# The first stage and the attention of layer 1 put into one block, with head 0's levels first and the other heads' maxima beside round 0

## The chip, the cores and the metric

The kernel runs on one core of one Trainium2 chip. The metric is the device time of one execution in microseconds, as the median of several runs. A profile of one execution comes beside the runs; times inside it are counted from the start of its span.

## The reference

A two-layer graph attention network, then a small feed-forward part with three attention experts, each with a residual. Cut to what the change touches:

```python
x = x + gnn(layernorm(x), edges, ...)          # 1250 nodes of 768, 40000 edges
def gat_conv(x, edge_index, W, a_src, a_dst, bias, heads, out_ch, concat):
    xl = (x @ W).reshape(n, heads, out_ch)     # layer 1: 4 heads of 256; layer 2: 1 head of 768
    alpha_src, alpha_dst = einsum(xl, a_src), einsum(xl, a_dst)
    e = leaky_relu(alpha_src[src] + alpha_dst[dst], 0.2)
    m = segment_max(e, dst)                    # the largest score of each destination and head
    e = exp(e - m[dst]);  alpha = e / (segment_sum(e, dst)[dst] + 1e-16)
    return segment_sum(xl[src] * alpha, dst) + bias
h  = relu(layer_norm(gat_conv(x, layer 1))) + (x @ Wr1 + br1)
h  = layer_norm(gat_conv(h, layer 2)) + (h @ Wr2 + br2)
x  = x + ffn(layernorm(x))
```

## The kernel before, in words

Nodes are padded to 1280, ten blocks of 128. The edges are counted into a dense table (source block by source lane by destination), so that attention is dense: a weight is exp(score) times the count.

`prepare` is the first stage: counting the edges, the product x W1 and the skip x Wr1, the attention scores of each node, and for each destination and head the largest score. For the latter VectorE walks over the ten source blocks (`mask`, L509) and keeps a minimum for each head in `lowest_p`; TensorE then turns each head's ten blocks (L774, ten transposes to a head), and VectorE reduces them to a column (L586). Four small operations (L590 to L593) make from it two level columns for each destination block: `level[:, 0]` and `level[:, 1]`. A block of code ends there, its semaphores are cleared, and `attend_and_project` begins a new one.

`attend_and_project` is the attention of layer 1, the layer norm and the products of layer 2. It has 12 rounds, a round being one head for a window of four (in the last window two) destination blocks, and ten units to a round, one for each source block. For a unit VectorE makes the score (L999), ScalarE the exponential (L1049), VectorE the weight (L1008) and TensorE the product with `xl` (L1129: four matmuls, eight records), summed over the round. VectorE is two scores ahead of its weights (AHEAD), and there are six weight buffers, so that score n waits for unit n - 6 to be used. A score needs the two level rows of its window and head in every partition. For rounds 1 to 11 they are stored to memory as rows (L906) and loaded broadcast (L884); for round 0 VectorE makes a diagonal of the level columns (L1021), and TensorE spreads it with a product by ones (L1111, `first_level`). L1113 turns the level columns into rows for the store.

In the second part of the same function TensorE makes for each block b the weight products and then the skip products (L1301); VectorE makes the scores (L1193), closes the skip of block b - 1 (`close_skip`, L1211 and L1213: the product plus the residual, plus a row of shifts) and SP stores it (L1175). At the end VectorE's last `mask` (L1224) is followed by ten transposes on TensorE (L1325), by the last half of the skip products there, and by VectorE's reduce and levels for layer 2 (L1255 to L1259). SP waits for the last store, the block ends, and `attend_and_turn`, the attention of layer 2, begins with its own diagonal (L1579).

Each engine runs its instructions in the order in which the code stands, SP's and POOL's DMA queues too; engines wait for each other by semaphores. Two parts of one block are only a jump on an engine; the end of a block is a barrier of all engines.

## Time and profile before

| | |
|---|---|
| runs | 1251.88, 1255.00, 1255.17; median 1255.0 us |
| the profiled execution | 1253.69 us, its span 1251.9 us |
| TensorE busy (matmul) | 1155.6 us, 92% of the span |
| VectorE busy | 861.8 us, 69% |
| ScalarE busy | 498.2 us, 40% |
| mean granted clock of TensorE | 0.971 |

The clock is in parts of full speed: 1.00 is 2.4 GHz and 0.50 is 1.2 GHz. A matmul of fp32 operands stands in the records as two. PE is TensorE's matmul, PEld its weight load, DVE VectorE, ACT ScalarE, POOL GpSimd and SPq the queue of SyncE. A bracket at a row's end tells how long the engine was idle before it and what ended the idling.

### The profile page before, as it was taken

To read this page: it belongs to the slowest core of one execution; us is meant where nothing else is said; L and a number is where in the kernel's file an instruction comes from. 1 tells how busy PE (TensorE), PEld (TensorE's weight loads), DVE (VectorE), ACT (ScalarE), POOL (GpSimd) and SP (SyncE) were. 2 spreads that over 40 slices of the span, in tenths; PEclk is the share of its full clock that TensorE was granted. 3 is DMA by queue.
4 is the path that set the end of the run, shared out by engine and by line. 5 is a ranking of instruction groups with operands and counts; after the bars stand their busy time and mean duration, and the time that the engine had idled before them with its cause. 6 is when DMAs were issued, how large, how long until landed. Compare 5 with 4: busy or idle time off the path is not lost. (4 is left out here: it accounts for less than half of the span.)

```text
span 1251.9 us, 17603 instructions
## 1 busy us (share of the span) xinstructions
PE 1155.6 (92%) x6530; PEld 979.1 (78%) x6530; DVE 861.8 (69%) x1795; ACT 498.2 (40%) x911; POOL 185.9 (15%) x259
## 2 busy tenths in 40 slices
PE   2799999995999999999997999699999999999897
PEld 1466667763888888888885888589888988898797
DVE  7988887997899988676666699735543553355243
ACT  4778884231564464011133355423332242224110
POOL 4644442200000000000001132220120020003000
PEclk9799999997999999999997999989999999999899
DMA  7111111232641114212245122220020012003243
GB/s 246 44 64 47 59 66 47 88 149 90 214 136 59 51 46 139 80 64 79 82 135 205 34 76 77 73 92 1 17 98 5 5 47 68 1 14 106 63 156 123
DMA packets 52210, 101.58 MB, mean 81 GB/s; under 512 B 6472, under 2 KB 27052, under 8 KB 52126
## 3 DMA queue, kind: packets, MB, share of 16 engines
q1 hardware_dynamic: 47278, 95.37, 22.6%
q10 hardware_dynamic: 4608, 4.98, 1.1%
q8 instruction: 52, 0.85, 0.3%
q14 instruction: 32, 0.26, 0.1%
q0 software_dynamic: 240, 0.12, 0.1%
HBM read 70.88 MB, written 29.57 MB: 80 GB/s over the span
## 5 line engine op out<-in xcount | busy, mean ns | idle before, releaser
L1129 PE MATMUL banks_m<-xl,weight_m 128*128 128x257 f32 x800 | 177.1, 383 | 3.0 <-DVE weight_m L1008 3.0
L1129 PEld LDWEIGHTS banks_m<-xl,weight_m 128*128 128x128 f32 x800 | 152.2, 191 | 28.4 <-DVE weight_m L1008 6.6
L1728 PE MATMUL banks_x<-xl,part_high 128*128 128x512 f32 (+1 forms) x400 | 101.9, 347 | 4.9 <-DVE part_low L1533 4.9
L1049 ACT ACTIVATE weight_m<-weight_m,src_col 128x512 f32<-128x512 f32 (+1 forms) x120 | 77.0, 650 | 73.6 <-DVE weight_m L999 73.4
L741 PE MATMUL banks<-skips_high,xT 128*128 128x512 f32 x240 | 88.1, 416 | 0.0
L741 PE MATMUL banks<-weight_high,xT 128*128 128x512 f32 x240 | 87.4, 418 | 0.0
L1301 PE MATMUL banks_m<-skips_m,xT_m 128*128 128x512 f32 (+1 forms) x480 | 85.1, 336 | 0.0
L435 DVE TENSOR_SCALAR key_hot<-key_ids,key 128x360 bf16<-128x360 f16 x316 | 83.1, 324 | 0.3 <-DVE key L535 0.3
L1728 PEld LDWEIGHTS banks_x<-xl,part_high 128*128 128x128 f32 x400 | 70.6, 194 | 15.0 <-DVE part_low L1533 5.8
L1301 PEld LDWEIGHTS banks_m<-skips_m,xT_m 128*128 128x128 f32 x480 | 74.4, 190 | 9.4
L1301 PE MATMUL banks_m<-weight_high,xT_m 128*128 128x512 f32 (+1 forms) x320 | 81.0, 340 | 0.0
L689 PE MATMUL banks<-key_hot,lane_hot 128*128 128x360 bf16 x320 | 67.0, 336 | 13.9 <-DVE table L446 9.6
L616 ACT ACTIVATE distance<-lane_ids,minus_lane 128x128 bf16<-128x128 f16 x237 | 77.1, 389 | 4.4 <-PE banks L689 4.4
L999 DVE SCALAR_TENSOR_TENSOR weight_m<-level_m,src_col 128x512 f32<-128x512 f32 (+1 forms) x110 | 71.1, 647 | 8.3 <-PE banks_m L1129 7.6
L1987 PE MATMUL banks_x<-v,prob_T 128*128 128x256 f32 x495 | 67.6, 292 | 5.5 <-DVE prob_T L2197 4.6
L1008 DVE SCALAR_TENSOR_TENSOR weight_m<-weight_m,table 128x512 f32<-128x512 f32 (+1 forms) x120 | 71.2, 594 | 0.2 <-ACT weight_m L1049 0.2
L1987 PEld LDWEIGHTS banks_x<-v,prob_T 128*128 128x128 f32 x495 | 63.7, 199 | 8.6 <-DVE prob_T L2197 7.1
L1957 PE MATMUL banks_x<-w_v_high,tokens 128*128 128x256 f32 x360 | 69.2, 283 | 0.0
L1728 PE MATMUL banks_x<-xl,part_low 128*128 128x512 f32 x200 | 69.0, 345 | 0.0
L1970 PE MATMUL banks_x<-kT,qT 128*128 128x512 f32 (+3 forms) x324 | 66.8, 354 | 0.0
L342 POOL TENSOR_SCALAR lane_hot<-lane_ids,lane_f 128x128 bf16<-128x128 f16 x79 | 52.6, 669 | 84.8 <-PE banks L689 84.6
L689 PEld LDWEIGHTS banks<-key_hot,lane_hot 128*128 128x128 bf16 x320 | 26.4, 102 | 49.1 <-DVE table L446 24.1
(298 smaller groups left out, 2522.9 us busy)
## 6 DMA issues: line engine op xcount, KB each, us to landing
xl_rows<-xl_t SPq DMA_DIRECT2D x10, 514.0 KB, 3.5
xl<-xl_rows SPq DMA_DIRECT2D x4, 1285.0 KB, 7.6
skip<-out_p SPq DMA_DIRECT2D x10, 512.0 KB, 2.9
skip_t_m<-skip SPq DMA_DIRECT2D x10, 512.0 KB, 3.3
w_raw<-in_L_ffn_Wqk SPq DMA_DIRECT2D x6, 768.0 KB, 5.9
xt<-in_x SPq DMA_DIRECT2D x10, 384.0 KB, 3.9
out_m<-in_x SPq DMA_DIRECT2D x10, 384.0 KB, 3.0
skip<-out_m SPq DMA_DIRECT2D x10, 384.0 KB, 2.3
```

The source lines that it names most:

```text
L435: last = dve.tensor_scalar(key_hot[:, u, j, :], key_ids[:, :], key[:, g * GROUP + j:g * GROUP + j + 1], None, ALU.is_equal)
L616: last = act.activation(distance[:, u, j, :], lane_ids[:, :], ACT.Square, bias=minus_lane[:, g * GROUP + j:g * GROUP + j + 1])
L689: last = pe.matmul(of[:, 0:KEYS], lane_hot[:, u, j, :], key_hot[:, u, j, :], start=j == 0, stop=j == GROUP - 1)
L741: last = pe.matmul(to[:, at:at + BANK], left[:, k, :], right[:, k, at:at + BANK], start=(of is w_parts and k == 0 and i == 0), stop=(k == ...
L999: dve.scalar_tensor_tensor(out=weight[n % WEIGHTS][:, 0:wide], in0=level[r % 2][:, 0, 0:wide] if r else first_level[0], scalar=src_col[:, ...
L1008: dve.scalar_tensor_tensor(out=weight[n % WEIGHTS][:, 0:wide], in0=weight[n % WEIGHTS][:, 0:wide], scalar=1.0, in1=table[:, s, first * P:f ...
L1049: act.activation(weight[n % WEIGHTS][:, 0:wide], weight[n % WEIGHTS][:, 0:wide], ACT.Exp, bias=src_col[:, s, head, 1:2]).then_inc(exp_read ...
L1129: last = pe.matmul(sums[r % 2][:, k, 0:HID + 1], weight[n % WEIGHTS][:, k * P:(k + 1) * P], xl[:, head, s, :] if r else xl_0[:, s, :], sta ...
L1301: last = pe.matmul(to[:, n:n + wide], left[:, k, :], right[:, k, n:n + wide], start=(k == 0 and i == 0), stop=(k == HKT - 1 and i == 2))
L1728: last = pe.matmul(sums[r % 2][:, k, bank, 0:columns], of[:, k * P:(k + 1) * P], to[:, s, at:at + columns], start=(s == 0 and i == 0), sto ...
L1957: last = pe.matmul(ps_v[b % 2], left[:, k, b * P:(b + 1) * P], right[2][:, k, :], start=(k == 0 and j == 0), stop=(k == KT - 1 and j == 2))
L1987: last = pe.matmul(ps_y[:, 0:HD], left[:, s, :], right[:, s, :], start=(s == 0 and j == 0), stop=(s == i and j == 2))
```

## The change

The two blocks of code become one. `prepare` no longer ends with the transposes, the reduces and the levels; it returns them as functions (`turn_lowest`, `reduce_lowest`, `levels_of`), which `attend_and_project` calls at places of its own. Head 0's level columns are made alone and spread at once. Head 3's transposes stand on TensorE between units 0 and 1 (TURN_LAST = 1), and its reduce, with the levels of heads 1 to 3, on VectorE in front of score 3. The transposes of all levels move from before unit 0 to before unit 3 (TURN_LEVELS = 3). Both level rows of round 0 are copied to SBUF by ScalarE. SP no longer waits for the stores of `prepare` at the end of a block but before the store of the levels; the first load of `xl` stands before that.

In the second part of `attend_and_project` the shift row is added to the residual first (`add_shift`), and the product last; SP doesn't wait for the last skip store at the block's end but before it loads the skip again in `attend_and_turn`, which for that uses other columns of `h` for its ones and diagonal.

```diff
+        def turn_lowest(pe, h):
+            pe.wait_ge(masked, (NB - 1) * HEADS + h + 1)
+            if h == 0:
+                pe.wait_ge(product_free, NB)
+            elif h == 1:
+                pe.wait_ge(skip_ready, NB)
+            else:
+                pe.wait_ge(reduced, h)
+            for b in range(NB):
+                last = pe.transpose(turn[h][:, b * P:(b + 1) * P], lowest[:, h, b * P:(b + 1) * P], ident[:, :])
+            last.then_inc(low_turned, 1)
+
+        def reduce_lowest(dve, h):
+            dve.wait_ge(low_turned, h + 1)
+            dve.tensor_reduce(cols[:, 0, h, :], turn[h].rearrange("p (b s) -> p b s", b=NB), axis=AX.X, op=ALU.min
+                              ).then_inc(reduced, 1)
+            dve.wait_ge(reduced, h + 1)
+
+        def levels_of(dve, first, end, link, ready):
+            least, score = cols[:, 0, first:end, :], cols[:, 1, first:end, :]
+            to = dst_col[:, :, first:end].rearrange("p b h -> p h b")
+            link(dve.tensor_tensor(score, to, least, ALU.subtract))
+            link(dve.scalar_tensor_tensor(out=score, in0=score, scalar=SLOPE, in1=score, op0=ALU.mult, op1=ALU.max))
+            dve.tensor_tensor(level[:, 0, first:end, :], to, score, ALU.subtract).then_inc(ready, 1)
+            dve.scalar_tensor_tensor(out=level[:, 1, first:end, :], in0=to, scalar=SLOPE, in1=score, op0=ALU.mult,
+                                     op1=ALU.subtract).then_inc(ready, 1)
...
             load_xl(1)
+            for of, count in stored_all:
+                sp.wait_ge(of, count)
             sp.wait_ge(level_moved, 1)
...
                 if t == NB // 2:
-                    sp.wait_ge(scored, t)
+
+                    sp.wait_ge(lowest_turned, HEADS)
                     load_xl(2)
...
-            act.wait_ge(spread, 1)
-            act.activation(level[0][:, 1, :], first_level[1], ACT.Copy).then_inc(first_level_ready, 1)
+            for i, k in enumerate((1, 0)):
+                act.wait_ge(spread, i + 1)
+                act.activation(level[0][:, k, :], first_level[k], ACT.Copy).then_inc(first_level_ready, 1)
             exponential(0)
-            act.wait_ge(level_turned, 1)
-            act.activation(level_T, ps_l[0:LEVELS, 0:P], ACT.Copy).then_inc(level_moved, 1)
             for t in range(UNITS + TAKE):
+                if t == TURN_LEVELS:
+                    act.wait_ge(level_turned, 1)
+                    act.activation(level_T, ps_l[0:LEVELS, 0:P], ACT.Copy).then_inc(level_moved, 1)
...
-            sp.wait_ge(skip_out, 16 * NB)
...
+            def add_shift(b):
+
+                if b == 0:
+                    dve.wait_ge(row_ready, 1)
+                dve.wait_ge(res_in[b % 2], 16 * (b // 2 + 1))
+                dve.tensor_tensor(out[b % 2][:, :], out[b % 2][:, :], shift_row[:, :], ALU.add).then_inc(shift_added, 1)
+
             def close_skip(b):
                 dve.wait_ge(skipped, b + 1)
-                dve.wait_ge(res_in[b % 2], 16 * (b // 2 + 1))
-                if b == 0:
-                    dve.wait_ge(row_ready, 1)
-                dve.tensor_tensor(out[b % 2][:, :], ps_s[:, 0:F2], out[b % 2][:, :], ALU.add).then_inc(summed, 1)
-                dve.wait_ge(summed, b + 1)
-                dve.tensor_tensor(out[b % 2][:, :], out[b % 2][:, :], shift_row[:, :], ALU.add).then_inc(skip_ready, 1)
+                dve.wait_ge(shift_added, b + 1)
+                dve.tensor_tensor(out[b % 2][:, :], ps_s[:, 0:F2], out[b % 2][:, :], ALU.add).then_inc(skip_ready, 1)
...
                 scores(b)
+                if b == NB - 1:
+                    add_shift(b)
                 if b == NB - 1:
                     mask(NB - 1)
...
-                    pe.wait_ge(summed, b)
+                    pe.wait_ge(skip_ready, b)
```

How the order of instructions changes is best seen on three pieces. (The line numbers of the changed kernel are others; x40 are forty of the same, and L1129 stands four times in a unit.) First TensorE, from the transposes of the four heads to the units, before:

```order
L774 MATMUL banks<-ident,lowest_p 128x128 x40
L216 UNCONDITIONAL_BRANCH
L1106 UNCONDITIONAL_BRANCH
L1111 MATMUL banks_m<-h_m 128x512 x2
L1113 MATMUL banks_m<-ident,level 80x128
L1129 MATMUL banks_m<-xl,weight_m 128x257 x380
```

And the same place of TensorE in the changed kernel:

```order
L759 MATMUL banks<-ident,lowest_p 128x128 x20
L1134 MATMUL banks<-h_m 128x512 x2
L759 MATMUL banks<-ident,lowest_p 128x128 x10
L1159 MATMUL banks<-xl,weight_m 128x257 x4
L759 MATMUL banks<-ident,lowest_p 128x128 x10
L1159 MATMUL banks<-xl,weight_m 128x257 x8
L1145 MATMUL banks<-ident,level 80x128
L1159 MATMUL banks<-xl,weight_m 128x257 x368
```

The spreading (L1111, now L1134) went ahead of head 2's transposes, and head 3's stand between units 0 and 1; the transposes of all levels (L1113, now L1145) moved behind unit 2. Now VectorE at the same place, from the four reduces to the first weight, before:

```order
L586 TENSOR_REDUCE cols_p<-banks 128x10 x4
L590 TENSOR_TENSOR cols_p<-dst_col,cols_p 128x40
L591 SCALAR_TENSOR_TENSOR cols_p<-cols_p 128x40
L592 TENSOR_TENSOR level<-dst_col,cols_p 128x40
L593 SCALAR_TENSOR_TENSOR level<-dst_col,cols_p 128x40
L216 UNCONDITIONAL_BRANCH
L986 UNCONDITIONAL_BRANCH
L1021 TENSOR_TENSOR h_m<-ident,level 128x1024
L999 SCALAR_TENSOR_TENSOR weight_m<-banks_m,src_col,level_m 128x512 x3
L1008 SCALAR_TENSOR_TENSOR weight_m<-weight_m,table 128x512
```

And in the changed kernel, where head 0's reduce and the first three of its four small operations stand ahead of these rows:

```order
L774 SCALAR_TENSOR_TENSOR level<-dst_col,cols_p 128x10
L1035 TENSOR_TENSOR h_m<-ident,level 128x1024
L764 TENSOR_REDUCE cols_p<-banks 128x10 x2
L1009 SCALAR_TENSOR_TENSOR weight_m<-level_m,src_col 128x512 x3
L1018 SCALAR_TENSOR_TENSOR weight_m<-weight_m,table 128x512
L764 TENSOR_REDUCE cols_p<-banks 128x10
L771 TENSOR_TENSOR cols_p<-dst_col,cols_p 128x30
L772 SCALAR_TENSOR_TENSOR cols_p<-cols_p 128x30
L773 TENSOR_TENSOR level<-dst_col,cols_p 128x30
L774 SCALAR_TENSOR_TENSOR level<-dst_col,cols_p 128x30
L1009 SCALAR_TENSOR_TENSOR weight_m<-level_m,src_col 128x512
L1018 SCALAR_TENSOR_TENSOR weight_m<-weight_m,table 128x512
```

Where four reduces stood before the levels, one stands before the diagonal (L1035), two between it and the first score, and the fourth, with four operations on thirty columns, between the first weight (L1018) and score 3. Last, VectorE at the end of the projection, from the last scores of a node to the diagonal of layer 2, before:

```order
L1198 TENSOR_TENSOR src_col<-small_m,slopes 128x3
L1224 SCALAR_TENSOR_TENSOR lowest_m<-absent_m,src_col,lowest_m 128x1280
L1203 TENSOR_TENSOR xl<-banks_m,xl 128x768
L1255 TENSOR_REDUCE cols_m<-banks_m 128x10
L1256 TENSOR_TENSOR cols_m<-dst_col,cols_m 128x10
L1257 SCALAR_TENSOR_TENSOR cols_m<-cols_m 128x10
L1258 TENSOR_TENSOR level<-dst_col,cols_m 128x10
L1259 SCALAR_TENSOR_TENSOR level<-dst_col,cols_m 128x10
L1211 TENSOR_TENSOR out_m<-banks_m,out_m 128x768
L1213 TENSOR_TENSOR out_m<-out_m,shift_row_m 128x768
```

And in the changed kernel:

```order
L1227 TENSOR_TENSOR src_col<-small_m,slopes 128x3
L1240 TENSOR_TENSOR out_m<-out_m,shift_row_m 128x768
L1256 SCALAR_TENSOR_TENSOR lowest_m<-absent_m,src_col,lowest_m 128x1280
L1232 TENSOR_TENSOR xl<-banks,xl 128x768
L1290 TENSOR_REDUCE cols_m<-banks 128x10
L1291 TENSOR_TENSOR cols_m<-dst_col,cols_m 128x10
L1292 SCALAR_TENSOR_TENSOR cols_m<-cols_m 128x10
L1293 TENSOR_TENSOR level<-dst_col,cols_m 128x10
L1294 SCALAR_TENSOR_TENSOR level<-dst_col,cols_m 128x10
L1245 TENSOR_TENSOR out_m<-banks,out_m 128x768
```

The addition of the shift went from behind L1211 to in front of the last `mask`.

## Rows read from the trace of the kernel before

**Rows 1.** Page, costliest groups: busy us, mean ns, idle before
```profile
L1129 PE MATMUL banks_m<-xl,weight_m 128*128 128x257 f32 x800 | 177.1, 383 | 3.0 <-DVE weight_m L1008 3.0
...
L1301 PE MATMUL banks_m<-skips_m,xT_m 128*128 128x512 f32 (+1 forms) x480 | 85.1, 336 | 0.0
```

**Rows 2.** Timeline, 300 to 330 us, all engines: start, duration, instruction, idle
```profile
300.55 3.75 PE L1111 MATMUL banks_m<-h_m 128*128 128x512 f32 x4 [5.61 <-DVE h_m L1021]
...
304.09 0.42 PE L1113 MATMUL banks_m<-ident,level 128*80 128x128 f32 x1
304.42 2.07 DVE L999 SCALAR_TENSOR_TENSOR weight_m<-banks_m,src_col,level_m 128x512 f32<-128x512 f32 x3 [4.02 <-PE banks_m L1111]
...
307.14 23.20 PE L1129 MATMUL banks_m<-xl,weight_m 128*128 128x257 f32 x98 [2.63 <-DVE weight_m L1008]
...
312.60 0.75 DVE L999 SCALAR_TENSOR_TENSOR weight_m<-banks_m,src_col,level_m 128x512 f32<-128x512 f32 x1 [0.47 <-PE banks_m L1129]
...
314.34 0.75 DVE L999 SCALAR_TENSOR_TENSOR weight_m<-banks_m,src_col,level_m 128x512 f32<-128x512 f32 x1 [0.39 <-PE banks_m L1129]
```

**Rows 3.** Timeline, 272 to 300 us, all engines
```profile
286.38 4.53 PE L774 MATMUL banks<-ident,lowest_p 128*128 128x128 f32 x20 [7.11 <-DVE lowest_p L509]
290.63 5.84 DVE L586 TENSOR_REDUCE cols_p<-banks 128x10 f32<-128x1280 f32 x4
...
292.25 2.68 PE L774 MATMUL banks<-ident,lowest_p 128*128 128x128 f32 x20 [1.35 <-DVE cols_p L586]
...
296.50 0.22 DVE L590 TENSOR_TENSOR cols_p<-dst_col,cols_p 128x40 f32<-128x40 f32 x1
...
297.13 0.21 DVE L593 SCALAR_TENSOR_TENSOR level<-dst_col,cols_p 128x40 f32<-128x40 f32 x1
...
299.17 1.23 DVE L1021 TENSOR_TENSOR h_m<-ident,level 128x1024 f32<-128x1024 f32 x1 [1.83 <-PEq L63]
```

**Rows 4.** Timeline, 652 to 692 us, all engines: the end of the projection
```profile
658.52 1.55 DVE L1224 SCALAR_TENSOR_TENSOR lowest_m<-absent_m,src_col,lowest_m 128x1280 f32<-128x1280 bf16 x1
...
660.13 1.31 PE L1325 MATMUL banks_m<-ident,lowest_m 128*128 128x128 f32 x10 [0.27 <-DVE lowest_m L1224]
...
663.00 0.17 DVE L1256 TENSOR_TENSOR cols_m<-dst_col,cols_m 128x10 f32<-128x10 f32 x1
...
663.50 0.16 DVE L1259 SCALAR_TENSOR_TENSOR level<-dst_col,cols_m 128x10 f32<-128x10 f32 x1
664.34 0.96 DVE L1211 TENSOR_TENSOR out_m<-banks_m,out_m 128x768 f32<-128x768 f32 x1 [0.68 <-PE banks_m L1301]
...
666.32 0.32 SPq L1175 DMA_DIRECT2D skip<-out_m  x1
...
669.89 0.69 DVE L1579 TENSOR_TENSOR result<-ident,level 128x512 f32<-128x512 f32 x1 [3.60 <-PEq L63]
```

**Rows 5.** DMA issues between 655 and 672 us: count, KB each, us to landing
```profile
skip<-out_m SPq DMA_DIRECT2D x1, 384.0 KB, 2.3
```

**Rows 6.** Timeline of VectorE, 478 to 545 us: the second part begins with L1185
```profile
485.71 1.20 DVE L1185 TENSOR_TENSOR xT_m<-banks_m,xT_m 128x1024 fp32r<-128x1024 f32 x1
...
508.99 0.96 DVE L1213 TENSOR_TENSOR out_m<-out_m,shift_row_m 128x768 f32<-128x768 f32 x1
```

**Rows 7.** The instructions of L999: ns min/median/max, first and last start
```profile
L999 DVE SCALAR_TENSOR_TENSOR weight_m<-level_m,src_col x110: 456/743/754, 317.9 to 481.4; 128x512 f32<-128x512 f32 x70, 128x256 f32<-128x256 f32 x40
```

**Rows 8.** Busy us by stretch: PE, PEld, DVE, ACT, POOL, PEclk, DMA, GB/s
```profile
298.50:304.50 6.00, 3.96 (x5) 1.37 (x5) 1.30 (x2) 0.60 (x1) 0.24 (x2) 0.50 0.68 213
...
308.60:311.60 3.00, 3.00 (x8) 2.35 (x8) 3.00 (x6) 1.48 (x3) 0.00 (x0) 0.50 0.79 195
```

**Rows 9.** DMA issues between 275 and 310 us: count, KB each, us to landing
```profile
xl<-xl_rows SPq DMA_DIRECT2D x2, 1285.0 KB, 7.2
...
level_m<-levels SPq DMA_DIRECT2D x2, 256.0 KB, 3.5
levels<-h_m SPq DMA_DIRECT2D x1, 40.0 KB, 1.5
```

More of the change, by code:

```diff
@@ L194, in split_products, with prepare @@
     return [(a[0], b[0]), (a[0], b[1]), (a[1], b[0])]
-def prepare(nc, x, src, dst, dst_groups, counts, w, w_parts, w_raw, w_skip, skips, skips_raw, a_src, a_dst, b_skip, skip,
+def prepare(nc, sem, banks, block, x, src, dst, dst_groups, counts, w, w_parts, w_raw, w_skip, skips, skips_raw, a_src, a_dst, b_skip, skip,
             xl_rows, src_col, level, places, table, ident, ones, eps_half, slopes):
@@ L228, in prepare @@
         rest_t, rest_key = sb("rest_t", [P, 3, GROUP], FP32), sb("rest_key", [P, GROUP], FP32)
-        xt = [sb(f"xt{u}", [P, C_IN], FP32) for u in (0, 1)]
-        xT = [[sb(f"xT{part}{u}", [P, KT, P], FP32R) for part in (0, 1)] for u in (0, 1)]
         stats = sb("stats_p", [P, NB, 20], FP32)
@@ L776, in prepare @@
-    return xl_0
-def attend_and_project(nc, table, table_2, table_in, weights, w2, xl_rows, xl_0, src_col, level_cols, levels, bias, gain,
-                       shift, skip, w_skip, a_src, a_dst, b_skip, shift_2, residual, counts, skip_2, xl_2, src_col_2,
+        def turn_lowest(pe, h):
[9 more added lines that the diff above has]
+            last.then_inc(low_turned, 1)
@@ L781, in attend_and_project @@
+        stored_all = ((skip_out, 16 * NB), (stored, 16 * NB))
+    return xl_0, turn_lowest, reduce_lowest, levels_of, low_turned, skipped, stored_all
+def attend_and_project(nc, sem, banks, block, prepared, table, table_2, table_in, weights, w2, xl_rows, src_col, level_cols, levels, bias, gain,
+                       shift, skip, w_skip, a_src, a_dst, b_skip, shift_2, residual, counts, skip_2, skip_2_out, xl_2, src_col_2,
                        level_cols_2, sum_columns, ident, eps_half, slopes, places):
@@ L1389, in attend_and_turn @@
     bias_row, gain_row = rows[:, 0, :], rows[:, 1, :]
-    ones, diagonal, level_T = h[:, NB - 1, 0:P], h[:, NB - 2, 0:2 * WIDTH], h[0:2 * NB, NB - 3, 0:P]
+    ones, diagonal, level_T = h[:, 0, 0:P], h[:, 1, 0:2 * WIDTH], h[0:2 * NB, 2, 0:P]
     diagonal = diagonal.rearrange("p (k b c) -> p k b c", k=2, b=WIDE)
@@ L2360, in places_of_prepare @@
     places["xl_t"] = [f_sb(f"xl_t{u}", [P, HEADS, HID + 1], FP32) for u in (0, 1)]
+    places["xt"] = [f_sb(f"xt{u}", [P, C_IN], FP32) for u in (0, 1)]
+    places["xT"] = [[f_sb(f"xT{part}{u}", [P, KT, P], FP32R) for part in (0, 1)] for u in (0, 1)]
     with ExitStack() as ctx:
```

155 lines of the change are left out of this document (78 added, 77 removed).

## The prediction

> **What bounds the kernel now.** I read the page first, then the order of time around the two places the change touches, then the granted clock there. The line of TensorE that does most of the first attention (L1129, 800 records) had only 3.0 us of idle before it [rows 1], 2.6 of them before its first record, and the projection's line behind it (L1301) had none [rows 1, 2]. So once the first round of that attention runs, TensorE is the bound: what its first units lose or win goes through to the end. VectorE shows the same from its side: after the first few units its L999 comes every 1.74 us and waits each time for TensorE [rows 2]. The change therefore matters in two gaps, where TensorE stands still because a stage ends and another begins.
>
> In the first gap VectorE reduces four heads in 5.84 us from 290.63, computes the levels until 297.34, and starts the next block's diagonal at 299.17: 1.83 us for the boundary [rows 3]. The diagonal takes 1.23 us, the two spreading products 3.54 us (300.55 to where L1113 starts, 304.09), and from the first score (304.42) to TensorE's first unit (307.14) it is 2.72 us [rows 2, 3]. In the second gap the last skip store is issued at 666.32, takes 2.3 us to land, and VectorE starts at 669.89 [rows 4, 5].
>
> **First boundary, up to unit 0.** The edits take the boundary away and let head 0 go ahead. VectorE's jump into the new code I cost at nothing: where it jumps between two parts of one block now, at 485.71, it starts without a gap [rows 6]. Reduce of head 0: 5.84/4 = 1.46, to 292.09. Its levels, four operations on ten columns: the same four of the second layer take 0.66 (663.00 to 663.66 [rows 4]), with a wait of 0.05, to 292.80. Diagonal 1.23, to 294.03; TensorE starts 0.15 later, as it does now, at 294.18. Spreading 3.54, to 297.72. Only now come the ten transposes of head 2, which stand behind the spreading on TensorE: 2.68/2 = 1.34 at the high clock, 4.53/2 = 2.27 at the low one [rows 3]. VectorE then has the reduce of head 2 in front of its first score: 1.46. And 2.72 to unit 0. With low clock in the spreading and high in the transposes (it had risen by 292.25 after 4.5 us of work there, as the same twenty transposes took 2.68 instead of 4.53 [rows 3]) this is 297.72 + 1.34 + 0.04 + 1.46 + 2.72 = 303.28, that is 3.86 us earlier than 307.14. All low gives 304.21, all high 301.51. ScalarE's copy of the second level row starts when the spreading is over and has until 300.6, when head 2's reduce is done, so it costs nothing; if that reduce were not in front, it would be the next to be late. The scores now read both rows from SBUF: the SBUF form has a median of 743 ns [rows 7], the PSUM form shows 0.75 us each [rows 2], so nothing.
>
> The Trainium skill (VectorE: DVE Perf Modes, The TRN2 errata) gives a PSUM source 62 cycles more than an SBUF source; by it, as an estimate, the three scores ahead of unit 0 would win 0.2 us together. This trace does not show it.
>
> **From unit 0 to unit 1.** Here I expect the gain to be given back. TensorE's order is unit 0, transposes of head 3, unit 1; VectorE's is weigh 0, reduce of head 3, levels of heads 1 to 3, score 3, weigh 1. Nothing of this overlaps: head 3's reduce waits for its transposes, these stand behind unit 0, and unit 1 waits for weigh 1 at the end of the row. Before, weigh 1 was done before unit 0 ended. The sum: unit 0 is 1.73 at the high clock (the spacing of L999 [rows 2]) and twice that, 3.46, at the low one; transposes 1.34 to 2.27; then 0.04 + 1.46 + 0.84 (296.50 to 297.34) + 0.66 (the spacing of the scores in the run of three that takes 2.07 us) + 0.68 and 0.06 for weigh 1, as it stands ahead of 307.14 = 3.74 [rows 2, 3].
>
> The clock: it was low for the first twenty transposes, behind some 7 us without work, high for the next [rows 3], at 0.50 in 298.5 to 304.5, and at 0.50 once more in 308.6 to 311.6, shortly after unit 0 had begun behind 2.6 us of idling [rows 2, 8]. After the change TensorE idles about 4.2 us before unit 0 and 3.7 before unit 1, so each part begins likely low. I take 3.0 for unit 0, 1.8 for the transposes and 2.6 for unit 1, between the ends in each case. Unit 1 starts at 303.28 + 3.0 + 1.8 + 3.74 = 311.82 and ends at 314.4. Before, score 7, which needs the buffer of unit 1, came at 312.60, about 0.2 after its end [rows 2], so at 312.4. **Plus 2.0 us.** All high: 310.05, minus 2.35; all low: 317.14, plus 4.74.
>
> The Trainium skill (TensorE: Matmul & The Clock Gate, What's actually happening) says the clock is low by default, activity releases it, and the place of the change differs from run to run; it advises against fitting a count of slow products. The trace agrees in that the clock fell in each long gap. By that rule neither end may be left out, which is what the range does on its own ground; a run that finds the high clock throughout is a rival below.
>
> **Levels for round 1.** The transposes of all levels move behind unit 2. TensorE now does them in the gap (0.42 at the low clock [rows 2]); after, about 0.2 on its path. ScalarE waits for them in front of exponential 4: about 0.6 after unit 2's end to have them, 0.25 for the copy, 0.72 for the exponential, 0.68 for weigh 4: unit 4 can start 2.3 after unit 2's end, where TensorE would be ready at 2.0. Together **plus 0.5**.
> On SP's queue the store of the levels and the two loads follow: the store lands after 1.5, a load in 3.5 [rows 9]. Unit 2 ends near 316.1, so the rows land at 316.9 + 1.5 + 0.4 (the second load's issue) + 3.5 = 322.3. VectorE wants score 10 when unit 4 ends, at 320.1; it waits 2.2, and weigh 8 behind it is done at 322.3 + 0.66 + 0.74 = 323.7. TensorE wants unit 8 at 320.1 + 3 x 1.73 = 325.3. So it is hidden by 1.6 us, no more. The load of xl for head 1 moves ahead by some 17 us and xl for head 2 waits for head 3's transposes: both are needed rounds later, so nothing. POOL's ones are set long before.
>
> **Second boundary.** The store is no longer awaited, and the shift is added ahead of time. But that addition now stands in front of the last mask (L1224 at 658.52), for which TensorE waits at 660.13 [rows 4]. It takes 0.96 [rows 6], less the 0.1 that was a gap: the transposes, the last half of the skip products and the last reading of PSUM all move by 0.85, 664.34 to 665.19, and this ends at 666.15 instead of 666.29. The boundary then costs the 1.83 of the first one: start at 667.98 instead of 669.89. **Minus 1.9.** Bounds: 0, if the boundary waits for the store in another way; minus 2.4, if it takes the 1.3 us that lie now between landing (668.6) and start. In the blocks before, the order of the two additions is free: L1213 ends at 509.95 [rows 6], and what would wait for it are the next skip products, which stand behind 48 weight products, so nothing; TensorE's idle before L1301 of 0.0 has that margin behind it [rows 1].
>
> **Sum:** +2.0 + 0.5 - 1.9 = +0.6 us. The profiled execution took 1253.69, so 1254.3; the median of the runs shown stands 1.3 above that execution, so against it 1255.6. Both are within 0.3% (3.8 us), which is about what a measurement of this kernel can tell from no change.
>
> **Rivals.**
> High clock throughout: TensorE is never slowed in the new gaps. First boundary -2.35 + 0.5, second -1.9: -3.75, 1251.2. For it: the clock was 1.00 during unit 0's first microsecond. Against: it was 0.50 in two of the pieces of work there [rows 8].
> The insertion hidden: if unit 1 did not stand behind head 3, the whole 3.86 would be kept, -5.3 in all, 1249.7. Against: the order of both engines.
> Level rows late: slower. If the loads took 7.2 us, as xl's do [rows 9], because the 1.3 MB of xl for head 2 are issued right behind them, the rows would land at 326.0 and unit 8 start at 327.4 instead of 325.3: +2.1 more, 1257.7. It decides from a landing of 5.1 us on.
> The second part does nothing (the boundary still waits for the store, or the mask's delay eats it): +2.5 in all, 1257.5.
>
> **Chances.** The forecast with its mixed clocks 0.52; high clock 0.16; hidden 0.07; late rows 0.12; second part without effect 0.13. The low clock throughout, inside the forecast, reaches 1258.4, and with late rows 1260.4. Faster by over 0.3%: half of the high clock, the hidden case, and a bit of scatter (the three runs shown lie 3.3 us apart), 0.17. Slower: half of late rows, a third of the dead second part, and the low end of the forecast, 0.19. Same 0.64. The range is 1250.5 to 1260.0: below it half of the hidden case and some of the high clock are left out, above it the sum of both slow things; the forecast's own is 1253 to 1258.5.
>
> **What would show it.** In the profile after: unit 0 near 303.3 but unit 1 not before 310; a wait of VectorE for TensorE of 3 to 5.5 us before the reduce of head 3; two idle pieces of TensorE of about 4 us; score 7 at 312 to 317; the levels' copy after unit 2 and score 10 waiting for its rows without a gap on TensorE; the last mask's transposes 0.85 later, and 2.8 us instead of 5.55 between the start of the last L1211 and the second layer's diagonal. I am wrong if unit 1 starts before 308, if TensorE waits again in round 0 or 1, or if the second boundary keeps its 3.60 us of VectorE idling.

## The result and the profile after

| | before | after |
|---|---|---|
| runs | median 1254.04 us of 11 | median 1257.85 us of 11 (1255.92 to 1259.03) |
| ratio, 95% interval | | 1.0030 (1.0020 to 1.0039) |
| the profiled execution | 1253.69, span 1251.9 | 1258.71, span 1256.9 |
| TensorE's mean granted clock | 0.971 | 0.975 |

One run of the kernel before took 1477.06 us; it is left out of the ratio. The changed kernel is slower by 3.8 us. Predicted was a sum of +0.6 us on 1255.0, that is 1255.6 and no change. 1257.85 lies inside the range, and the ratio of 1.0030 stands at the 0.3% up to which the prediction spoke of no change. The sum had the right sign and a sixth of the size.

The row of the page for the products of the first attention, as L1129 in [rows 1]:

```profile
L1159 PE MATMUL banks<-xl,weight_m 128*128 128x257 f32 x800 | 180.9, 388 | 8.4 <-DVE weight_m L1018 8.4
```

Its idle grew from 3.0 to 8.4 us, and its busy time from 177.1 to 180.9. Nothing was added to these 800 records: 3.8 us more of busy time is work at the lower clock. Where both happen is seen in order of time (start, duration, instruction, idle before it), to be held against [rows 2, 3]:

```profile
292.42 1.49 DVE L764 TENSOR_REDUCE cols_p<-banks 128x10 f32<-128x1280 f32 x1
...
294.63 1.22 DVE L1035 TENSOR_TENSOR h_m<-ident,level 128x1024 f32<-128x1024 f32 x1
...
296.00 3.26 PE L1134 MATMUL banks<-h_m 128*128 128x512 f32 x4 [3.31 <-DVE h_m L1035]
...
299.06 1.68 PE L759 MATMUL banks<-ident,lowest_p 128*128 128x128 f32 x10
...
300.85 1.49 DVE L764 TENSOR_REDUCE cols_p<-banks 128x10 f32<-128x1280 f32 x1 [3.59 <-PE banks L759]
...
302.37 2.08 DVE L1009 SCALAR_TENSOR_TENSOR weight_m<-level_m,src_col 128x512 f32<-128x512 f32 x3
...
305.11 3.80 PE L1159 MATMUL banks<-xl,weight_m 128*128 128x257 f32 x8 [4.37 <-DVE weight_m L1018]
...
308.69 1.98 PE L759 MATMUL banks<-ident,lowest_p 128*128 128x128 f32 x10
...
310.71 1.49 DVE L764 TENSOR_REDUCE cols_p<-banks 128x10 f32<-128x1280 f32 x1 [5.66 <-PE banks L759]
...
313.59 0.68 DVE L1018 SCALAR_TENSOR_TENSOR weight_m<-weight_m,table 128x512 f32<-128x512 f32 x1
...
314.33 6.72 PE L1159 MATMUL banks<-xl,weight_m 128*128 128x257 f32 x16 [3.66 <-DVE weight_m L1018]
...
320.88 0.27 PE L1145 MATMUL banks<-ident,level 128*80 128x128 f32 x1
320.99 9.29 PE L1159 MATMUL banks<-xl,weight_m 128*128 128x257 f32 x41
```

This profile's first reduce stands 1.79 us later than that of before. The code ahead of it is the same, and in the thirteen profiled executions of this study it stands between 290.4 and 292.6 with no pattern by kernel, so I count from it. Unit 0 starts 12.69 us behind it, where it was 16.51: 3.8 us won, as worked out. But unit 3 starts 28.57 us behind it; before, unit 2 ended about 23.5 behind it (score 8 at 314.34 [rows 2], less 0.2). 5 us are lost by there. TensorE idles 4.37 and 3.66 us, and between these waits unit 0 takes 3.6 us instead of the 1.73 of the high clock; units 1 and 2 behind the second wait take 6.55 instead of 3.46. The kernel before did not run them at the high clock throughout either: from 307.14 to about 314.14 its three units took 7.0 us, against 10.1 now.

The granted clock in the pieces of this stretch, as [rows 8] (stretch, its length, busy time of each engine, clock, share of the DMA engines, GB/s):

```profile
301.00:305.00 4.00, 0.00 (x0) 0.00 (x0) 3.96 (x5) 1.84 (x3) 0.00 (x0) 0.79 0.00 0
305.10:308.70 3.60, 3.60 (x9) 2.75 (x10) 0.00 (x0) 0.11 (x1) 0.00 (x0) 0.50 0.00 0
308.70:310.70 2.00, 1.97 (x11) 1.73 (x9) 0.00 (x0) 0.00 (x0) 0.00 (x0) 0.64 0.00 0
310.70:314.30 3.60, 0.00 (x0) 0.00 (x0) 3.49 (x8) 0.60 (x1) 0.00 (x0) 0.90 0.00 0
314.30:317.60 3.30, 3.27 (x8) 2.63 (x9) 3.17 (x5) 0.13 (x1) 0.00 (x0) 0.50 0.00 0
317.60:320.90 3.30, 3.30 (x11) 2.57 (x10) 0.00 (x0) 0.00 (x0) 0.00 (x0) 0.58 0.00 0
```

The clock is 0.79 and 0.90 in the mean while TensorE has nothing to do, and 0.50 and 0.58 while it works. In half microseconds the rise lies inside the last transposes, which end at 310.67:

```profile
309.50:310.00 0.50, 0.50 (x5) 0.50 (x4) 0.00 (x0) 0.00 (x0) 0.00 (x0) 0.50 0.00 0
310.00:310.50 0.50, 0.50 (x5) 0.43 (x3) 0.00 (x0) 0.00 (x0) 0.00 (x0) 0.84 0.00 0
310.50:311.00 0.50, 0.17 (x2) 0.00 (x0) 0.29 (x1) 0.00 (x0) 0.00 (x0) 1.00 0.00 0
```

So unit 0 and most of the transposes ran at the low clock, only the last half microsecond of that work had the high one, most of the wait behind it had it for nothing, and it is gone when unit 1 starts. The Trainium skill (TensorE: Matmul & The Clock Gate, HAM oscillation — how this bites in real kernels) describes this for products that wait again and again for data: each short burst starts at the low clock. These rows agree, with two bursts.

The level rows of round 1 land 4.6 us behind their issue: VectorE waits 1.07 us for them, TensorE not at all, as its one run of 41 records from 320.99 shows. (The first row here is weight 4, which waits for ScalarE.)

```profile
322.11 0.69 DVE L1018 SCALAR_TENSOR_TENSOR weight_m<-weight_m,table 128x512 f32<-128x512 f32 x1 [4.64 <-ACT weight_m L1068]
...
323.06 0.80 SPq L890 DMA_DIRECT2D level_m<-levels  x2
...
323.97 0.37 SPq L895 DMA_DIRECT2D xl<-xl_rows  x1
...
327.66 0.75 DVE L1009 SCALAR_TENSOR_TENSOR weight_m<-level_m,src_col 128x512 f32<-128x512 f32 x1 [1.07 <-DMA level_m<-levels]
```

At the second boundary, as [rows 4], the last closing addition L1245 starts at 671.96 and the diagonal 3.11 us later instead of 5.55:

```profile
665.28 0.95 DVE L1240 TENSOR_TENSOR out_m<-out_m,shift_row_m 128x768 f32<-128x768 f32 x1
666.14 1.55 DVE L1256 SCALAR_TENSOR_TENSOR lowest_m<-absent_m,src_col,lowest_m 128x1280 f32<-128x1280 bf16 x1
...
667.75 1.31 PE L1360 MATMUL banks<-ident,lowest_m 128*128 128x128 f32 x10 [0.77 <-DVE lowest_m L1256]
...
671.96 0.96 DVE L1245 TENSOR_TENSOR out_m<-banks,out_m 128x768 f32<-128x768 f32 x1 [0.68 <-PE banks L1336]
...
675.07 0.69 DVE L1615 TENSOR_TENSOR result<-ident,level 128x512 f32<-128x512 f32 x1 [2.15 <-PEq L63]
```

The two spans add up so: 1.79 ahead of the first reduce; from there to the last inverse of the attention (L1027, before L1017) 200.13 instead of 194.81, **+5.32**; from there to the last closing addition 179.41 instead of 178.90, **+0.51**; to the diagonal **−2.44**; behind it −0.18. Together 5.0, the difference of the spans. "First reduce to last inverse" is used below for every kernel; it is the part that the first boundary alone sets.

That piece has a scatter of its own. In second_alone below, whose code up to there is that of the kernel before, it is 195.98 instead of 194.81, and most of the difference lies in one row. The second twenty transposes, 2.68 us in [rows 3], took 3.84 us at a granted clock of 0.50:

```profile
294.25 3.84 PE L774 MATMUL banks<-ident,lowest_p 128*128 128x128 f32 x20 [1.35 <-DVE cols_p L586]
```

### The profile page after: what moved, and what is told of

It is laid out like the page before. It is cut to its first block and busy times, and to the rows that moved or that the text cites. A ratio compares the mean times of both kernels' runs of the same rounds, so it can differ in the third digit from the quotient of the medians.

```text
span 1256.9 us, 17573 instructions
## 1 busy us (share of the span) xinstructions
PE 1161.6 (92%) x6530; PEld 983.4 (78%) x6530; DVE 862.2 (69%) x1799; ACT 499.1 (40%) x912; POOL 185.0 (15%) x259
## 5 line engine op out<-in xcount | busy, mean ns | idle before, releaser
L1159 PE MATMUL banks<-xl,weight_m 128*128 128x257 f32 x800 | 180.9, 388 | 8.4 <-DVE weight_m L1018 8.4
L1159 PEld LDWEIGHTS banks<-xl,weight_m 128*128 128x128 f32 x800 | 154.0, 194 | 34.2 <-DVE weight_m L1018 11.8
L1336 PE MATMUL banks<-skips_m,xT_m 128*128 128x512 f32 (+1 forms) x480 | 85.1, 336 | 0.0
L1009 DVE SCALAR_TENSOR_TENSOR weight_m<-level_m,src_col 128x512 f32<-128x512 f32 (+1 forms) x120 | 78.8, 658 | 7.1 <-PE banks L1159 5.5
L1336 PEld LDWEIGHTS banks<-skips_m,xT_m 128*128 128x128 f32 x480 | 74.4, 190 | 9.4
L1336 PE MATMUL banks<-weight_high,xT_m 128*128 128x512 f32 (+1 forms) x320 | 81.0, 340 | 0.0
L1018 DVE SCALAR_TENSOR_TENSOR weight_m<-weight_m,table 128x512 f32<-128x512 f32 (+1 forms) x120 | 71.7, 599 | 4.8 <-ACT weight_m L1068 4.8
```

What stands on the lines that cost most here:

```text
L1009: dve.scalar_tensor_tensor(out=weight[n % WEIGHTS][:, 0:wide], in0=level[r % 2][:, 0, 0:wide], scalar=src_col[:, s, head, 2:3], in1=level[ ...
L1159: last = pe.matmul(sums[r % 2][:, k, 0:HID + 1], weight[n % WEIGHTS][:, k * P:(k + 1) * P], xl[:, head, s, :] if r else xl_0[:, s, :], sta ...
L1336: last = pe.matmul(to[:, n:n + wide], left[:, k, :], right[:, k, n:n + wide], start=(k == 0 and i == 0), stop=(k == HKT - 1 and i == 2))
```

## The experiments

Each ratio is against the kernel before, run beside it. That kernel's median was 1253.63 us beside first_alone, second_alone, fill and late_reduce, 1253.67 beside all_before, shift_after_mask, both_late and both_late_shift, and 1254.81 beside the other three. The changed kernel itself was not run again.

**first_alone** and **second_alone.** The two parts of the change apart. In first_alone the closing addition and the shift stand as before and SP waits for the last store again; second_alone is the kernel before with the edits of the second part alone. The shift is added by `add_shift`, ahead of `close_skip` and of the last mask; the wait for the last store moves to before the loads of the skip in `attend_and_turn`, whose ones and diagonal take other columns of `h`:

```diff
-                dve.tensor_tensor(out[b % 2][:, :], ps_s[:, 0:F2], out[b % 2][:, :], ALU.add).then_inc(summed, 1)
-                dve.wait_ge(summed, b + 1)
-                dve.tensor_tensor(out[b % 2][:, :], out[b % 2][:, :], shift_row[:, :], ALU.add).then_inc(skip_ready, 1)
+                dve.wait_ge(summed, b + 1)
+                dve.tensor_tensor(out[b % 2][:, :], ps_s[:, 0:F2], out[b % 2][:, :], ALU.add).then_inc(skip_ready, 1)
...
-            sp.wait_ge(skip_out, 16 * NB)
```

> The change's first part alone (one block, head 0 first, head 3 beside round 0), the end of the projection as before. Theory A (the first part loses 5.4 us around units 0 to 2, the second part wins 2): slower than before by 5 to 6 us, near 1259.5, and from the last closing addition to the second layer's diagonal 5.5 us again. Theory B (the loss lies elsewhere, in the moved places or the 1.8 us that the profile shows ahead of the first reduce): about the time of the changed kernel or less.

> The second part alone on the kernel before: shift added first, last skip store not awaited at the block's end. Theory A: 2 us faster than before, near 1252; in the profile the last mask's transposes are 0.85 us later and VectorE's idling ahead of the second layer's diagonal falls from 3.60 to about 2.1. Rival (the mask's delay eats it): no difference from before.

Measured: first_alone 1259.48 us, ratio 1.0046 (1.0032 to 1.0060), first reduce to last inverse 200.51; second_alone 1250.84, ratio 0.9982 (0.9973 to 0.9991), 195.98 there, and 2.58 us from the closing addition to the diagonal. first_alone, which awaits the store again, has 6.08 us there, where 5.5 was expected and the kernel before has 5.55: VectorE idles 4.13 us ahead of its diagonal and not 3.60. What the half microsecond is stays open. The ratios multiply to 1.0028, about the 1.0030 of both together. So by the medians the first part loses 5 to 6 us and the second wins 2 to 3.

**fill.** 31 small products of the identity, 17 and 14, stand on TensorE in the waits ahead of units 0 and 1 (two records each); every wait of the changed kernel is kept.

```diff
+            def fill(bank, of, at, count):
+                pe.wait_ge(of, at)
+                for _ in range(count):
+                    pe.matmul(banks[:, bank * BANK:bank * BANK + P], ident[:, :], ident[:, :], start=True, stop=True)
+
             turn_lowest(pe, 2)
+            for of, at, count in ((first_level_ready, 2, 6), (scored, 1, 6), (scored, 2, 2), (scored, 3, 3)):
+                fill(0, of, at, count)
...
                     turn_lowest(pe, 3)
+                    for of, at, count in ((first_level_ready, 2, 7), (level_ready, 4, 4), (scored, 4, 3)):
+                        fill(7, of, at, count)
```

> The changed kernel with TensorE kept at work in its two new waits by 31 products of the identity whose results nobody reads (17 ahead of unit 0, 14 behind head 3's transposes), let go in groups as VectorE proceeds. Theory A1 (the missed 3 us are the clock): units 0, 1 and 2 take 1.75 us each instead of 3.6, 3.3 and 3.3, so from unit 0's start to unit 3's about 10.5 us instead of 15.9, and the time falls by 4 to 5 us to about 1253. Rival (the waits themselves are the price, the clock is a bystander): the units stay long or the products delay unit 0, and the time stays within 1 us of 1257.9 or grows.

Measured: 1251.57 us, ratio 0.9979 (0.9968 to 0.9989). TensorE in order of time (L1139 the added products, L1168 the units):

```profile
301.22 2.72 PE L1139 MATMUL banks<-ident 128*128 128x128 f32 x22 [1.10 <-DVE weight_m L1009]
303.78 1.90 PE L1168 MATMUL banks<-xl,weight_m 128*128 128x257 f32 x8
305.51 1.25 PE L759 MATMUL banks<-ident,lowest_p 128*128 128x128 f32 x10
306.61 1.73 PE L1139 MATMUL banks<-ident 128*128 128x128 f32 x14
309.17 1.83 PE L1139 MATMUL banks<-ident 128*128 128x128 f32 x14 [0.83 <-DVE level L774]
310.83 3.63 PE L1168 MATMUL banks<-xl,weight_m 128*128 128x257 f32 x16
```

and its granted clock (busy time of TensorE only):

```profile
305.50:308.00 2.50, 2.50 (x24) 1.00 0.00 0
308.00:310.80 2.80, 1.97 (x17) 1.00 0.00 0
310.80:314.40 3.60, 3.60 (x19) 1.00 0.00 0
```

The clock is 1.00 throughout. From unit 0 to unit 3 it is 10.63 us (303.78 to 314.41) instead of 15.88, which is 5.25 less. Unit 0 starts 13.22 us behind the first reduce instead of 12.69, as its weight was ready and the added products still stood in front of it; so first reduce to last inverse is 4.72 less, 195.41 instead of 200.13. Unit 1 still starts 5.3 us behind the end of unit 0, since the order is as it was. With the high clock, then, the new order costs about what the earlier start of unit 0 gives (195.41 against 194.81 of before, which itself had 1.8 us of low clock in its three units). The medians give more, 6.3 us; the 1.6 us beyond the profile's piece are not traced.

**late_reduce.** The other way to be rid of the second wait: head 3's transposes stay where they are, but its reduce and the levels go behind three more scores and weights on VectorE, and ScalarE's copy of the level rows two units later.

```diff
-    TURN_LAST, TURN_LEVELS = 1, 3
+    TURN_LAST, REDUCE_LAST, TURN_LEVELS, MOVE_LEVELS = 1, 4, 3, 5
...
-                if t == TURN_LAST:
+                if t == REDUCE_LAST:
                     reduce_lowest(dve, 3)
...
-                if t == TURN_LEVELS:
+                if t == MOVE_LEVELS:
                     act.wait_ge(level_turned, 1)
```

> The changed kernel with head 3's reduce and the levels of heads 1 to 3 moved on VectorE from before score 3 to before score 6; its transposes stay between units 0 and 1 on TensorE; ScalarE's copy of the levels moves behind exponential 5. Theory A2 (the row reduce, levels, score 3, weigh 1 between units 0 and 1 is the loss): no idle of TensorE between the transposes and unit 1, the clock rises during unit 0 or 1, unit 0's start to unit 3's 9 to 10.5 us instead of 15.9, time near 1252. Rival (the levels then land too late for round 1, or the clock stays low anyway): 1256 or more.

Measured: 1249.99 us, ratio 0.9972 (0.9962 to 0.9983), first reduce to last inverse 192.72. TensorE:

```profile
303.73 3.79 PE L1159 MATMUL banks<-xl,weight_m 128*128 128x257 f32 x8 [4.37 <-DVE weight_m L1018]
307.32 1.72 PE L759 MATMUL banks<-ident,lowest_p 128*128 128x128 f32 x10
308.87 3.63 PE L1159 MATMUL banks<-xl,weight_m 128*128 128x257 f32 x16
```

Unit 0 is as slow as in the changed kernel, but its weight of unit 1 is there when the transposes end, so TensorE does not stop again, and units 1 and 2 find the high clock. Unit 3 starts 21.39 us behind the first reduce instead of 28.57. Of the 7.2 us some 3 are the clock of units 1 and 2 (3.47 instead of 6.55), the rest nearly all the wait. From unit 0 to unit 3 it is 8.7 us, where 9 to 10.5 was expected. The levels then come later for round 1: VectorE waits 2.67 us for their rows, and TensorE still does not.

**all_before.** TURN_LAST = 0: all forty transposes ahead of unit 0.

> The changed kernel with head 3's transposes, its reduce and the levels of heads 1 to 3 ahead of unit 0 instead of ahead of unit 1 (VectorE's ahead of score 2). Theory A: the same work, but TensorE waits once and not twice: unit 0 starts about 3.7 us later (transposes, reduce, levels), but units 0 to 2 follow each other, the clock rises during them, so that unit 3 starts about 3 us earlier than in the changed kernel; near 1254.5. Rival (only taking it out of the way helps): 1257 to 1259.

Measured: 1250.07 us, ratio 0.9964 (0.9951 to 0.9977), better than expected. Unit 0 starts 15.51 us behind the first reduce, 2.8 later than in the changed kernel, but units 0 to 2 then run in one piece behind one wait. Unit 3 comes 8.44 us behind unit 0 (305.88 to 314.32), where it was 15.88:

```profile
305.88 8.49 PE L1159 MATMUL banks<-xl,weight_m 128*128 128x257 f32 x24 [3.66 <-DVE weight_m L1018]
314.21 0.27 PE L1145 MATMUL banks<-ident,level 128*80 128x128 f32 x1
```

First reduce to last inverse is 195.50, 4.6 less than in the changed kernel, where I had expected unit 3 some 3 us earlier: one wait and one slow start (0.50 from 305.9 to 312) instead of two. It gains nothing over before in this stretch (194.81); its gain is that of the second part. Its median is 7.8 us below that of the changed kernel, 3.2 more than this piece. Its profile had 1.7 us less behind the diagonal, which I can't put down to the edit.

**shift_after_mask.** In the last block the shift is added behind the last mask, not in front of it.

```diff
                 if b == NB - 1:
-                    add_shift(b)
-                if b == NB - 1:
                     mask(NB - 1)
+                    add_shift(b)
```

> The changed kernel with block 9's shift added behind the last mask instead of ahead of it. If the mask's delay of 0.85 us is real and on the path: the last closing addition and the second layer's diagonal come 0.8 us earlier, 1257.1; the transposes of the last mask wait less. Rival (VectorE is busy later there, so that the low part's subtraction and the reduce move instead): nothing.

Measured: 1256.55 us, ratio 1.0021 (1.0012 to 1.0030); from the last inverse to the last closing addition 178.56 us instead of 179.41. That this is the predicted 0.85 to the hundredth is chance. Over all profiles of this study that stretch is 179.17 to 179.42 in the six kernels with the shift in front of the last mask, and 178.56 to 178.86 in the five with the shift behind it: 0.6 in the mean. The medians differ by 1.3 with intervals that overlap.

**both_late** and **both_late_shift.** Head 2's transposes and reduce also go beside the units (late_reduce with the edit below; TURN_NEXT is 1, REDUCE_NEXT and TURN_LAST 3, REDUCE_LAST and TURN_LEVELS 5, MOVE_LEVELS 7), in the second kernel with the shift behind the mask as well.

```diff
-            reduce_lowest(dve, 2)
             for n in range(AHEAD):
...
+                if t == REDUCE_NEXT:
+                    reduce_lowest(dve, 2)
...
-            turn_lowest(pe, 2)
...
+                if n == TURN_NEXT:
+                    turn_lowest(pe, 2)
```

> Like late_reduce, and head 2's transposes too only behind unit 0, its reduce before score 5, head 3's transposes before unit 3 with its reduce before score 7, the levels' transposes before unit 5. Theory A: unit 0 no longer stands behind a transpose and a reduce: it starts 2 us earlier counted from the first reduce (10.7 instead of 12.7 us), and 1 to 2 us are won against late_reduce, near 1248.5. Rival (the levels for round 1 then land too late, or the transposes between the units take it back): 1250 or more, and a wait of VectorE for the level rows that reaches TensorE.

> both_late and shift_after_mask together: the sum of both, 0.8 us below both_late, near 1247.7, if the two are independent; else that of both_late.

Measured: 1252.11 us, ratio 0.9987 (0.9974 to 0.9999), and 1250.17, ratio 0.9966 (0.9953 to 0.9979). Unit 0 starts 10.34 us behind the first reduce, 2.3 earlier than in late_reduce, yet the first is slower than that kernel and the second no better. Here the rival "level rows late" of the prediction comes true in its effect, in both_late:

```profile
317.32 0.80 SPq L890 DMA_DIRECT2D level_m<-levels  x2
318.23 0.37 SPq L895 DMA_DIRECT2D xl<-xl_rows  x1
...
322.28 0.75 DVE L1009 SCALAR_TENSOR_TENSOR weight_m<-level_m,src_col 128x512 f32<-128x512 f32 x1 [4.34 <-DMA level_m<-levels]
...
323.68 1.65 PE L1161 MATMUL banks<-xl,weight_m 128*128 128x257 f32 x3 [2.75 <-DVE weight_m L1018]
```

The rows land 5 us behind their issue (317.32 to 322.28) and TensorE stands 2.75 us before unit 8. In both_late_shift they take 4.6 us (316.17 to 320.81) and the wait is 2.43. The clock once more adds to it in the one and not in the other: the first line is the work behind the wait in both_late, the second in both_late_shift.

```profile
323.60:325.00 1.40, 1.32 (x3) 1.13 (x4) 1.40 (x4) 0.86 (x2) 0.00 (x0) 0.50 1.08 376
322.20:323.50 1.30, 1.28 (x6) 1.15 (x7) 1.30 (x3) 0.76 (x2) 0.00 (x0) 1.00 1.09 381
```

In both_late it stays low to almost 327 (0.53 in the mean from 325 to 327), and first reduce to last inverse is 195.89 against 194.21 in both_late_shift. That is more than the edit to the shift can give, since it acts only behind the last inverse.

**both_late_shift_xl.** As both_late_shift, and SP loads xl for head 2 only when the level rows have landed.

```diff
                     sp.wait_ge(lowest_turned, HEADS)
+                    sp.wait_ge(level_in[1], 32)
                     load_xl(2)
```

> Heads 2 and 3 both beside the units, the shift behind the mask, and SP loads xl for head 2 only once the level rows of round 1 have landed. Theory A (the level rows landed after 5 us because the 1.3 MB of xl were issued right behind them; alone they take 3.5): score 10 comes about 1.5 us earlier than the 4.34 us wait shown, TensorE idles about 1 us before unit 8 and not 2.4 to 2.75; the time is 1248.7, against 1250.2 without this wait. Rival B (the loads take 5 us for another reason, the store to memory ahead of them): no change, TensorE idles 2.4 us before unit 8 and the time is 1250.2. Rival C: xl for head 2 comes too late for round 2 and TensorE waits for it before unit 20.

Measured: 1251.52 us, ratio 0.9975 (0.9966 to 0.9985). The loads are issued at 317.03 and score 10 starts at 321.06, so 4.0 us instead of the 4.6 of both_late_shift: the 1.3 MB behind them cost 0.6, not 1.5, and TensorE idles 1.84 us instead of 2.43. TensorE does not wait for xl of head 2 before unit 20 (rival C). The time is not better; the interval overlaps that without the wait. Round 1's rows are simply asked for too late once heads 2 and 3 are both beside the units.

**late_reduce_shift** and **late_fill.** The edits of late_reduce and shift_after_mask together, and the same with the 17 added products ahead of unit 0. (The first expectation says "two more scores"; the edit, as in late_reduce, has three. The 34 of the second are records; they are the 17 plain products of fill, not transposes.)

> The changed kernel with head 3's reduce and the levels of heads 1 to 3 moved behind two more scores (in front of score 6), and with the shift row added behind the last mask. Theory A (the loss is the clock and the waits of units 0 to 2; the mask's 0.85 us delay goes through to the end): the two gains, 7.4 us from the first move as its profile showed and 0.85 from the second, add up; by medians late_reduce took 1249.99, so 1249.2, ratio 0.996 to 0.997. Rival B (the shift's delay is hidden as soon as the rest is faster): 1250.0, no better than the first move alone. In the profile under A: 178.6 us from the last inverse of the layer norm to the last closing addition, not 179.4.

> late_reduce_shift with 34 extra small transposing products of the identity on TensorE in the wait ahead of unit 0 (their results are not read). Theory A (unit 0 takes 3.8 us only because the clock fell in the wait ahead of it): unit 0 takes 1.73 us, head 3's transposes follow it 2 us earlier. Whether this reaches the end depends on weights 1 and 2: in late_reduce the weights 1 and 2 stood ready behind the transposes, so units 1 and 2 start some 2 us earlier too, if weight 1 is there by then; 1247.5, against 1249.2 without the extra products. Rival B (the next thing, head 3's reduce and the levels, sets the end and takes the 2 us back as a wait before unit 3): 1249.2, no change, with an idle piece of TensorE of about 2 us before unit 3 or 4.

Measured: late_reduce_shift 1249.36 us, ratio 0.9957 (0.9942 to 0.9972), the fastest kernel of the study, 5.4 us below the kernel before beside it and 8.5 below the changed one. From its last inverse (484.01) to its last closing addition (662.75) it is 178.7 us. late_fill took 1250.96, ratio 0.9973 (0.9962 to 0.9985). That is 1.6 us more where 1.7 less was expected. In its profile the added products do what they should near unit 0. TensorE in late_reduce_shift:

```profile
303.58 3.79 PE L1159 MATMUL banks<-xl,weight_m 128*128 128x257 f32 x8 [4.37 <-DVE weight_m L1018]
...
309.13 3.63 PE L1159 MATMUL banks<-xl,weight_m 128*128 128x257 f32 x16
```

and in late_fill, where L1166 are the units:

```profile
305.06 1.90 PE L1166 MATMUL banks<-xl,weight_m 128*128 128x257 f32 x8
...
307.89 3.63 PE L1166 MATMUL banks<-xl,weight_m 128*128 128x257 f32 x16
```

Unit 0 starts 1.5 us later, partly since weight 0 was ready later and partly behind the added products, takes half as long, and units 1 and 2 start 1.24 us earlier. This gain holds up to the last inverse (482.77 against 484.01) and is not in the medians. In the profile it goes behind the diagonal of layer 2, whose code is the same in both: 585.1 us against 579.8. Its spreading product takes 2.05 us instead of 1.44 there, and a load of tokens (yt, at 1183.86) holds TensorE for 0.97 us; the other 3.7 us are not traced. Whether late_fill does this each time, or these two executions differ by chance, stays open.

## Why the prediction was right, and the terms that were not

- **What bounds it; the order of events.** Right. The change acts at the two boundaries, the first part loses and the second wins; first_alone and second_alone show both signs. The time came out inside the range with one term 3.0 us too small, and in two places errors of smaller pieces cancelled, as told below.
- **First boundary up to unit 0: −3.86.** Measured −3.82 (12.69 against 16.51 behind the first reduce). That it agrees so closely is luck: the spreading was priced at the low clock, 3.54, and took 3.06 (296.00 to 299.06), and head 2's transposes with the wait behind them were priced at the high one, 1.38, and took 1.79 (299.06 to 300.85). The 16.51 is not firm either; second_alone has 17.66. The jump into the new code cost nothing, and the scores from SBUF take 2.08 us for three, as the 2.07 of [rows 2]. The estimate of 0.2 us by the figure for a PSUM source in the Trainium skill (VectorE: DVE Perf Modes, The TRN2 errata) is not borne out.
- **Unit 0 to unit 1 (+2.0), with unit 2 behind it.** This is the mis-sized term. Its pieces: unit 0 3.0, measured 3.58; head 3's transposes 1.8, measured 2.02; reduce, levels, score 3 and weigh 1 3.74, measured 3.62 (310.71 to 314.33); unit 1 2.6 and unit 2 1.73 at the high clock, measured 6.55 for the two. That is 2.2 us in the last piece and 3.0 in all; with it the first part would have been forecast at +5.5, and the profile has +5.3. The step that failed reads "I take 3.0 for unit 0, 1.8 for the transposes and 2.6 for unit 1, between the ends in each case". There was no ground for the middle behind a wait of 4 us: [rows 8] showed a low clock after a wait of 2.6 us already, and the two longer waits that the prediction itself foresaw made the low end the likely one, for unit 2 too. "All low" gave 4.74 for this term; measured it is 5.0. fill shows what the clock does here: with it at 1.00 and the order unchanged the same pieces take 5.25 us less.
- **Levels' move: +0.5.** Measured 0.2 to 0.4. Unit 3 stood 0.11 us behind unit 2, and unit 4 started 1.86 us behind unit 3 (322.85) where a unit takes 1.74. From unit 3 to the last inverse it is 171.56 us in the changed kernel, and 171.3 before, if unit 3 started at 314.14 there. The slow units 1 and 2 did not help: with fast ones, in fill, it is 171.56 too. One sign was missed. Score 7 was to come at 312 to 317 and came at 322.71: it stands behind weight 4, and VectorE waited 4.64 us for that weight's exponential, behind the copy of the levels. TensorE lost no more by it. The loads of the rows took 4.6 us from the first issue and not 3.9, and the margin of 1.6 held; both_late shows what lies beyond it.
- **Second boundary: −1.9.** Measured +0.51 and −2.44, so −1.9, where the sum had +0.85 and −2.76. The total is right and both parts are off, so that too is luck. TensorE's wait for the last mask grew from 0.27 to 0.77 us, by 0.5; counted from the row ahead of the addition (L1198, now L1227) the mask starts 0.69 us later. And the end of the block cost VectorE 2.15 us, not 1.83 (1.63 in second_alone). The difference between kernels with the shift in front of the mask and behind it is 0.6.
- **Rivals.** High clock throughout did not occur by itself. fill brings it about from head 2's transposes on and gives 1251.57, where the rival said 1251.2; but against the kernel before beside it this is a ratio of 0.9979, some 2.6 us less, where the rival said 3.75. The second part without effect is refuted by second_alone. Late level rows did not hold here. In both_late the rows did come too late, but because they were asked for later in the round; a load time of 7.2 us was seen in no run. The low clock throughout, put at 1258.4 inside the forecast, comes nearest to what was measured, 1257.85, and that by its mechanism too.

## What to carry to other kernels

When an instruction that others wait for is put between two short pieces of TensorE's work, price the pieces at the low clock unless the row shows otherwise: here, behind two waits of about 4 us, three units of 1.73 us each took 10.1 us together. One long wait is cheaper than two short ones around a small piece of work, and best is to keep a few weights in hand, so that the inserted step has cover (late_reduce). A store that is no longer awaited at a barrier is a gain of its own; what is moved to make it possible should stand behind what TensorE waits for, not in front (0.6 us here). And compare the pieces of a sum with the profile even where the total agrees.

## What the runs showed of the hardware

- The granted clock can be high exactly where it is of no use: 0.90 in a wait of 3.6 us, 0.50 in the first 3.3 us of the work behind it. The Trainium skill (TensorE: Matmul & The Clock Gate, What's actually happening) has the throttled state as the default that activity releases. The trace agrees, and the release came late: behind 5 us of work, with half a microsecond of it left.
- The same work need not get the same clock. The same twenty transposes behind the same wait of 1.35 us took 2.68 us in the profile of before and 3.84 in that of second_alone; behind waits of 2.75 and 2.43 us the clock was 0.50 in both_late and 1.00 in both_late_shift.
- Added products whose results nobody reads won 6.3 us of 1258 by the medians, 4.7 in the piece that they act on, where they filled two waits. Ahead of unit 0 alone, where no second wait followed, no gain could be measured.
- From their issue to the score that waits for them, two broadcast loads of level rows took 4.6 to 5.0 us in the ten profiles of the changed kernel and its variants with a load of 1.3 MB issued 0.9 us behind them, and 4.0 in the one with that load kept back.
- The stretch ahead of the first reduce differs by up to 2.2 us between profiled executions of the same code, and the one behind layer 2's diagonal by 2.7 us in eleven of them (580.0 to 582.7; 579.8 and 585.1 in late_reduce_shift and late_fill). One execution of each kernel can't tell 2 us. Pieces counted from a common event can, but not 1 us if TensorE's clock has a part in them: from the first reduce to the last inverse the two profiles with the code of before differ by 1.17 us.
